# The exponentials of one attention unit in sixteen as a polynomial on VectorE and GpSimd, the rest in groups of three banks on ScalarE

## The edit

Units are taken in spans of 16 (four key tiles). The first 15 of a span are 5 groups of three banks for ScalarE; there is no group of four. The 16th, in a bank of its own (bank 6), is VectorE's and GpSimd's: VectorE scales and clamps the scores (1 instruction), GpSimd rounds them and builds the power of two as an integer (2 instructions), and VectorE takes the remainder and a polynomial of degree five in it, whose last step multiplies by the power of two (6 instructions, each waiting for the one ahead of it). The polynomial's leading factor is moved into the values and ones of those keys and heads. TensorE scores such a unit a span ahead, and its product comes in the second group of the span behind. In the first two spans of a block VectorE also does the evacuation, reciprocals and minimum of the block before, the reciprocals now in two halves. The number of matmuls is unchanged. The bulk of the diff (the second attention run, for inputs whose bound underflows, follows it alike):

```diff
-SIZES = (4, 3, 3, 3, 4, 3, 3, 3, 3, 3) * 4
-NGRP = len(SIZES)
-FIRST = tuple(sum(SIZES[:n]) for n in range(NGRP))
-RINGS = (0, 4, 7, 11)
-RING = 14
+SPAN = 16
+SIZE = 3
+GP = SPAN // SIZE
+NGRP = UNITS // SPAN * GP
+NPER = UNITS // SPAN
+OWN = 6
+RING = SPAN + 1
...
+LOG2E_4 = float(np.float32(0.25 / np.log(2.0)))
+ROUND = 12582912.0
+POW_HI = -0.0013276472454890609
+POW = (-753.212158203125, 522.086669921875, -180.93751525878906, 41.80864715576172, -7.2877349853515625)
...
+        own_z, own_t, own_e = (two([CH]) for _ in range(3))
+        own_r, own_m = take([CH]), take([CH])
...
+        OWN_OPS = 7
+        AGAIN_STEPS = NPER * OWN_OPS
+
+        def own_read(k):
+
+            return 1 if k == 0 else k * OWN_OPS - 5
+
+        def own_done(k):
+
+            return k * OWN_OPS + 8
...
+            def score(bank, t, h, par, j):
+
+                for c in range(P // VW):
+                    keys = slice(t * P + c * VW, t * P + (c + 1) * VW)
+                    mm = pe.matmul(ps[VW * c:VW * (c + 1), bank, :], k_sb[par][0:QKROWS, h, keys],
+                                   q_sb[j][0:QKROWS, h, :], start=True, stop=True)
+                return mm
+
             def scores(n, par, j):
 
-                for i in range(SIZES[n]):
-                    t, h = divmod(FIRST[n] + i, GH)
-                    for c in range(P // VW):
-                        keys = slice(t * P + c * VW, t * P + (c + 1) * VW)
-                        mm = pe.matmul(ps[VW * c:VW * (c + 1), bank_of(n) + i, :], k_sb[par][0:QKROWS, h, keys],
-                                       q_sb[j][0:QKROWS, h, :], start=True, stop=True)
+                for i, unit in enumerate(scored_units(n)):
+                    mm = score(bank_of(n) + i, *divmod(unit, GH), par, j)
                 mm.then_inc(sc_s, 1)
+
+            def own_scores(k, par, j):
+
+                score(OWN, own_tile(k), GH - 1, par, j).then_inc(own_sc, 1)
...
+            def next_own(k):
+
+                u, p = divmod(k, NPER)
+                if u == NG * NC:
+                    return
+                if p == 0:
+                    if u % NC == 0:
+                        pe.wait_ge(grp_in[u // NC % 2], (u // NC // 2 + 1) * 16 * (NPROD + 1))
+                    pe.wait_ge(q_in[u % 2], (u // 2 + 1) * Q_IN)
+                pe.wait_ge(own_step, own_read(k - 1))
+                own_scores(p, u // NC % 2, u % 2)
...
+                        k = u * NPER + n // GP
                         if u % NC == 0 and tile_of(n) >= KT1 and (n == 0 or tile_of(n - 1) < KT1):
                             pe.wait_ge(kv_rest_in[g % 2], (g // 2 + 1) * 16 * (NPROD + 1))
+                        if u == 0 and n == 0:
+                            own_scores(0, 0, 0)
+                        elif n % GP == 0:
+                            next_own(k + 1)
                         pe.wait_ge(exp_s, u * NGRP + (n - 1 + AHEAD))
                         scores(n, g % 2, j)
+                        if u == 0 and n == 0:
+                            next_own(1)
                         if n >= 2 or u >= 1:
                             owner = (u if n >= 2 else u - 1) // NC
                             for t in tiles_done(n - 2):
@@ -856,8 +927,10 @@
                                     if u % NC == 0:
                                         pe.wait_ge(v_in[g % 2], (g // 2 + 1) * 16)
                                     pe.wait_ge(o_s, u + 1)
+                                if t % GH == GH - 1:
+                                    pe.wait_ge(own_step, own_done(u * NPER + t // GH))
                                 products(owner % 2, t % KT)
...
-                    ring, bank = RINGS[n % 4], bank_of(n)
-                    act.activation(prob[:, ring:ring + SIZES[n], :], ps[:, bank:bank + SIZES[n], :],
+                    ring, bank = SIZE * (n % GP), bank_of(n)
+                    act.activation(prob[:, ring:ring + SIZE, :], ps[:, bank:bank + SIZE, :],
...
-                pool.memset(vst[j].rearrange("p s (h w) -> p s h w", w=VW)[:, :, :, 0:DK], 1.0).then_inc(one_s, 1)
+                pool.memset(vst[j].rearrange("p s (h w) -> p s h w", w=VW)[:, 0:ST - 1, :, 0:DK], 1.0).then_inc(one_s, 1)
+                last = vst[j][:, ST - 1, :].rearrange("p (g h w) -> p g h w", g=NG, h=GH)
+                pool.memset(last[:, :, 0:GH - 1, 0:DK], 1.0).then_inc(one_s, 1)
+                pool.memset(last[:, :, GH - 1, 0:DK], POW_HI).then_inc(one_s, 1)
...
+            def powers(step, count, i):
+
+                pool.wait_ge(own_step, step)
+                pool.tensor_scalar(own_t[i], own_z[i], ROUND, None, ALU.add).then_inc(own_pow, 1)
+                pool.wait_ge(own_pow, count + 1)
+                pool.tensor_scalar(own_e[i].bitcast(I32), own_t[i], 127.0 - ROUND, float(1 << 23), ALU.add, ALU.mult).then_inc(own_pow, 1)
+
+            for k in range(NG * NC * NPER):
+                powers(own_read(k), 2 * k, k % 2)
...
+            dve.tensor_scalar(bv_own[:], bv1.rearrange("p (g h d) -> p g h d", g=NG, h=GH)[:, :, GH - 1], POW_HI, None, ALU.mult).then_inc(sgn_s, 1)
...
-            def attention(run):
-                for g in range(NG):
-                    gg = run * NG + g
-                    with dve.Fori(0, NC) as qb:
-                        u = qb + gg * NC
-                        dve.wait_ge(pv_s, u * KT + (KT + 3))
-                        dve.wait_ge(o_out, u * (32 * GH) + 32 * GH)
-                        dve.tensor_copy(o_sb, ps[:, ACC, :]).then_inc(o_s, 1)
-                        dve.wait_ge(o_s, u + 2)
-
-                        dve.tensor_scalar(r_sb, o_sb, DEN_MIN, None, ALU.max).then_inc(r_s, 1)
-                        dve.wait_ge(r_s, u * 2 + 1)
-                        dve.reciprocal(r_sb, r_sb).then_inc(r_s, 1)
-                        if run == 0:
-                            dve.tensor_reduce(lowest[:, 1:2], o_sb, AX.X, ALU.min).then_inc(low_s, 1)
-                            dve.wait_ge(low_s, u * 2 + 1)
-                            dve.tensor_tensor(lowest[:, 0:1], lowest[:, 0:1], lowest[:, 1:2], ALU.min).then_inc(low_s, 1)
-                            dve.wait_ge(low_s, u * 2 + 2)
+            def own_exponent(i, scored):
+
+                dve.wait_ge(own_sc, scored)
+                dve.tensor_scalar(own_z[i], ps[:, OWN, :], LOG2E_4, -126.0, ALU.mult, ALU.max).then_inc(own_step, 1)
+
+            def own_power(step, i, power, free, between=None):
+
+                dve.wait_ge(own_pow, power - 1)
+                dve.scalar_tensor_tensor(own_r, own_t[i], ROUND, own_z[i], ALU.subtract, ALU.subtract).then_inc(own_step, 1)
+                src = own_r
+                for n in range(4):
+                    dve.wait_ge(own_step, step + (n + 1))
+                    dve.scalar_tensor_tensor(own_m, src, POW[4 - n], own_r, ALU.add, ALU.mult).then_inc(own_step, 1)
+                    src = own_m
+                    if n == 1 and between:
+                        between()
+                dve.wait_ge(own_pow, power)
+                if free is not None:
+                    dve.wait_ge(pv_s, free)
+                dve.wait_ge(own_step, step + 5)
+                dve.scalar_tensor_tensor(prob[:, SPAN - 1 + i, :], own_m, POW[0], own_e[i], ALU.add, ALU.mult).then_inc(own_step, 1)
+
+            def evacuate(u):
+
+                dve.wait_ge(pv_s, u * KT + (KT + 3))
+                dve.wait_ge(o_out, u * (32 * GH) + 32 * GH)
+                dve.tensor_copy(o_sb, ps[:, ACC, :]).then_inc(o_s, 1)
+
+            def first_reciprocals(u):
+
+                dve.wait_ge(o_s, u + 2)
+                dve.tensor_scalar(r_sb, o_sb, DEN_MIN, None, ALU.max).then_inc(r_s, 1)
+                dve.wait_ge(r_s, u * 3 + 1)
+                dve.reciprocal(r_sb[:, 0:CH // 2], r_sb[:, 0:CH // 2]).then_inc(r_s, 1)
+
+            def other_reciprocals(u):
+
+                dve.reciprocal(r_sb[:, CH // 2:CH], r_sb[:, CH // 2:CH]).then_inc(r_s, 1)
+
+            def smallest(u):
+
+                dve.tensor_reduce(lowest[:, 1:2], o_sb, AX.X, ALU.min).then_inc(low_s, 1)
+                dve.wait_ge(low_s, u * 2 + 1)
+                dve.tensor_tensor(lowest[:, 0:1], lowest[:, 0:1], lowest[:, 1:2], ALU.min).then_inc(low_s, 1)
+                dve.wait_ge(low_s, u * 2 + 2)
+
+            def straight_attention():
+
+                own_exponent(0, 1)
+                last = NG * NC * NPER - 1
+                for k in range(last + 1):
+                    u, p = divmod(k, NPER)
+                    if k < last:
+                        own_exponent((k + 1) % 2, k + 2)
+                    else:
+                        dve.wait_ge(own_step, own_done(k - 1))
+                        dve.sem_inc(own_step, 1)
+                    own_power(own_done(k) - 6, k % 2, 2 * k + 2, k * GH - 1 if k >= 2 else None,
+                              (lambda: evacuate(u - 1)) if p == 0 and u else None)
+                    if p == 0 and u:
+                        first_reciprocals(u - 1)
+                    if p == 1 and u:
```

(128 more changed lines are left out.)

## The program it belongs to

```python
q = split_heads(x @ Wq + bq); k = split_heads(x @ Wk + bk); v = split_heads(x @ Wv + bv)
q = _rope(q, pos_offset=0);   k = _rope(k, pos_offset=0)
scores = jnp.einsum('bhqd,bhkd->bhqk', q, k) / np.sqrt(D_K)   # 16 heads x 4096 x 4096
probs = jax.nn.softmax(scores, axis=-1)
attn = jnp.einsum('bhqk,bhkd->bhqd', probs, v)
out = attn.transpose(0, 2, 1, 3).reshape(B, S, D_MODEL) @ Wo + bo
```

## The kernel as it stood

| | before |
|---|---|
| time, median of 3 runs | 2893.67 us (2893.18 to 2896.02) |
| the profiled execution's own time | 2895.98 us |
| its span | 2894.2 us |
| PE (TensorE matmuls) busy | 2664.7 us, 92% |
| ACT (ScalarE) busy | 2051.5 us, 71% |
| DVE (VectorE) busy | 814.3 us, 28% |
| POOL (GpSimd) busy | 180.2 us, 6% |

### Profiler output for the unedited kernel

How to read it: one execution, slowest core, us unless ns; L and a number is a source line. 1 busy time by engine, 2 the same in 40 slices (tenths; PEclk the granted TensorE clock), 3 DMA queues, 4 the chain that set the end, 5 groups by cost and what they waited for, 6 DMA issues and landing times.

```text
span 2894.2 us, 60485 instructions
## 1 busy us (share of the span) xinstructions
PE 2664.7 (92%) x27180; PEld 1104.8 (38%) x27180; DVE 814.3 (28%) x1722; ACT 2051.5 (71%) x1545; POOL 180.2 (6%) x86
## 2 busy tenths in 40 slices
PE   6999787879797999999999999999999999999977
PEld 3555434333343333333333333333333333333336
DVE  4555667575755000100010001000100010001047
ACT  2222102020204999999999999999999999999951
POOL 2110103030303000000000000000000000000020
PEclk9999988888888999999999999999999999999989
DMA  3000103030306211211010102001211000000222
GB/s 119 30 29 30 44 8 117 15 124 8 109 8 125 54 20 22 45 33 18 12 28 18 33 19 49 11 11 20 44 23 33 18 18 14 11 11 17 96 78 73
DMA packets 101218, 115.17 MB, mean 40 GB/s; under 512 B 12553, under 2 KB 79379, under 8 KB 100883
## 3 DMA queue, kind: packets, MB, share of 16 engines
q1 hardware_dynamic: 99653, 110.21, 15.0%
q10 hardware_dynamic: 1302, 1.05, 0.1%
HBM read 68.78 MB, written 42.43 MB: 38 GB/s over the span
## 4 chain that ended last, share of the span: by engine, by line
PE 36%; ACT 26%; issue 25%; DVE 11%; DMA 0%; SPq 0%; DVEq 0%; ACTq 0%
ACT room L1042 24%; PE ps L806 9%; PE ps L813 7%; PE ps L593 7%; PE ps L737 6%; PE ps L666 2%; PE ps L574 2%; DVE room L1351 1%; PE ps L899 1%; ACT room L920 1%; PE ps L706 1%; DVE ln_stats L1129 1%; DVE room L1150 1%; DVE room L1404 1%; DVE room L1194 1%
## 5 line engine op out<-in xcount | busy, mean ns | idle before, releaser
L1042 ACT ACTIVATE room<-ps 128x1536 f32<-128x1536 f32 (+1 forms) x1280 | 1849.9, 1542 | 21.8 <-PE ps L806 21.8
L806 PE MATMUL ps<-room 99*32 99x512 bf16 x16384 | 1107.1, 380 | 48.8 <-DMA room<-shq 14.1
L813 PE MATMUL ps<-room 128*32 128x512 f32 x8192 | 1060.3, 593 | 9.5 <-DVE room L1404 8.4
L806 PEld LDWEIGHTS ps<-room 99*32 99x32 bf16 x16384 | 402.6, 95 | 1004.9 <-ACT room L1042 618.5
L1404 DVE COPY room<-ps 128x512 f32<-128x512 f32 x32 | 22.1, 691 | 1706.6 <-PE ps L813 1706.6
L920 ACT ACTIVATE room<-ps 128x1024 f32<-128x1024 f32 (+2 forms) x81 | 74.3, 932 | 563.5 <-PE ps L574 534.2
L593 PE MATMUL ps<-room 128*128 128x512 f32 x640 | 309.3, 641 | 37.1 <-DVE room L1287 17.4
L813 PEld LDWEIGHTS ps<-room 128*32 128x32 f32 x8192 | 245.0, 110 | 230.1 <-DVE room L1404 21.2
L737 PE MATMUL ps<-room 128*128 128x512 f32 x512 | 226.9, 600 | 8.0 <-DVE room L1336 8.0
L593 PEld LDWEIGHTS ps<-room 128*128 128x128 f32 x640 | 129.4, 207 | 201.3 <-issue 162.2
L574 PE MATMUL ps<-ident,room 128*128 128x128 f32 (+2 forms) x650 | 100.8, 307 | 89.7 <-DVE room L1150 48.1
(11 more groups left out here) (126 smaller groups left out, 1053.9 us busy)
## 6 DMA issues: line engine op xcount, KB each, us to landing
room<-q_parts SPq DMA_DIRECT2D x192, 64.0 KB
room<-k_parts SPq DMA_DIRECT2D x24, 384.0 KB
room<-in_L_attn_x SPq DMA_DIRECT2D x16, 512.0 KB, 4.0
v_scratch<-room SPq DMA_DIRECT2D x8, 1024.0 KB, 5.0
room<-v_scratch SPq DMA_DIRECT2D x8, 1024.0 KB, 9.5
attn_scratch<-room SPq DMA_DIRECT2D x256, 32.0 KB, 1.7
room<-attn_scratch SPq DMA_DIRECT2D x16, 512.0 KB, 7.3
k_parts<-room SPq DMA_DIRECT2D x48, 128.0 KB, 3.7
```

The costliest lines, as they stand in the source:

```text
L806: mm = pe.matmul(ps[VW * c:VW * (c + 1), bank_of(n) + i, :], k_sb[par][0:QKROWS, h, keys], q_sb[j][0:QKROWS, h, :], start=True, stop=True)
L813: mm = pe.matmul(ps[VW * h:VW * (h + 1), ACC, :], v_sb[par][:, t, h * VW:(h + 1) * VW], prob[:, place(t * GH + h), :], start=(t == 0), sto ...
L1042: act.activation(prob[:, ring:ring + SIZES[n], :], ps[:, bank:bank + SIZES[n], :], ACT.Exp, scale=DK ** -0.5).then_inc(exp_s, 1)
```

## Measured

The kernel now needs 1.2% less time.

| | before | after |
|---|---|---|
| time, median of 4 runs | 2893.91 us (2893.18 to 2896.02) | 2859.64 us (2858.70 to 2861.96) |
| span of the profiled execution | 2894.2 us | 2857.6 us |

The ratio is 0.9882, with a 95% interval of 0.9864 to 0.9899: 34.3 us faster.

The account below looks back on a forecast made before the run. ScalarE was taken to bound the attention before; after, TensorE's 6.88 us plus about 0.25 us for bank waits gives 7.13 us a span, 0.14 us less. Over 256 spans that saves 36 us: 2857 us, range 2795 to 2905 us.

Parts of the forecast that it names:

- a loop between TensorE and ScalarE: Between score groups without a product, exponentials (1.46 us) plus handovers outlast TensorE's 1.51 us of work, adding about 0.25 us a span.
- What ScalarE alone would give: Attention exponentials: five three-bank groups take 6.8 us a span, 0.47 us less, which over 256 spans would be 120 us.
- TensorE's floor: TensorE's unchanged attention work: 3.44 us of scores and 3.44 us of products, 6.88 us a span.
- the handovers: Passing banks between TensorE and ScalarE, there and back: some 0.3 us by estimate.
- VectorE and GpSimd off the path: Per span, VectorE under 6 us of 7.1; GpSimd's two instructions about 1.2 us each, latency hidden by scoring a span ahead.
- The rival: VectorE and GpSimd slow each other in SBUF: span 7.4 us, kernel about 2930 us; chance of any slower result 0.15.
- The tail: The kernel's end, a few us of VectorE's tail, hardly counts.

## Review

### Why the prediction was right

Forecast were 2857 us and 7.13 us for a span (16 units, five groups of scores, of which there are 256); measured were 2859.6 us and 7.13 us, against 7.28 us before. The gain comes from ScalarE, which set the pace of the kernel before (it stood idle for 11.0 us in 1475) and now has five three-bank exponentials for 16 units, instead of four of them and a four-bank one. What keeps the gain at 37 us is a loop between TensorE and ScalarE and, below it, TensorE's own work. Point by point:

- **What ScalarE alone would give.** The forecast took a three-bank exponential to cost 1.36 us, five of them 6.8 us against 7.27 us, worth 120 us in all. The trace of the kernel before bears out the 1.36 us: in 990 places the next exponential followed a three-bank one without a gap, and there it started 1.36 us after it on average. Of the 120 us, 37 us came. One slip: 5 x 1.442 is 7.21 us, while the 7.27 us used in the sum is the time of five groups with ScalarE's idle time at the ends of blocks. The sum was right to use 7.27, since that idle time went: before, ScalarE waited for scores for 21.8 us in 34 places of the whole attention, and after for 8.4 us in 3 places. So some 13 of the 37 us answer to the ends of blocks, a share that the forecast didn't name.
- **TensorE's floor.** Forecast were 6.88 us a span from pieces of 0.86 and 0.215 us. With VectorE's unit scored behind group 2 instead of ahead of group 0, the kernel ran on TensorE alone, at 6.92 us. Against the 6.8 us estimated for ScalarE, a pace that no run reached, this floor keeps back some 30 of the 120 us.
- **The main limit: a loop between TensorE and ScalarE.** The forecast said that where no product lies between two groups of scores, the exponentials (1.46 us) and the handovers outlast the 1.51 us of TensorE's work beside them, and add 0.25 us to a span. For the handovers it took 0.3 us, an estimate for which it gave no row; they are 0.27 us. The profile after shows this very loop: no product is issued between the scores of groups 2 and 3 of a span, and the scores of group 3 wait for the exponentials of group 1, 1.46 us and 0.27 us of handovers against 1.51 us, which is 0.22 us. Scoring VectorE's unit in that place, with no work added or taken away, brought the kernel from 2859.6 to 2805.5 us, so the loop keeps back 54 us. With 37 us gained and 30 us kept back by TensorE's floor the 120 us are about accounted for. Cutting ScalarE's work by 0.85 us a span, by leaving out the exponentials of one unit in each of two groups, gave 52 us where it shortened those of groups 1 and 2 (2807.8 us), and nothing in groups 3 and 4 (2859.8 us).
- **How exact the sum was.** The mechanism was right, but the agreement of 7.13 with 7.13 us is in part luck: the floor is 0.04 us longer than forecast and what the loop adds about 0.04 us shorter.
- **VectorE and GpSimd off the path.** Forecast were at most 0.745 us for each of VectorE's seven instructions and under 6 us of its work a span; its four middle steps took 0.83 us on average, and the window 1225 to 2660 us has 1185.97 us in 201 spans, 5.9 us. GpSimd's two instructions took 1.86 and 0.79 us against 1.2 us each. The rival, by which the two slow each other until VectorE's seven average 0.95 us and a span takes 7.4 us, did not come: they averaged 0.77 us, VectorE waited for TensorE for 191.5 us of that window, and halving the width of its four middle steps left the time at 2858.9 us.
- **The tail** was forecast as hardly counting; what follows the start of the last exponential grew by 3.1 us, from 108.8 to 111.9 us. Of this 2.7 us lie ahead of the first addition that GpSimd makes behind the attention, which began 13.4 us after that exponential's start instead of 10.7 us. Why is open.

A busy share could not have told this. TensorE's matmuls were busy for 99.3% of the window after and ScalarE for 98.4%, and yet 54 us could be had without taking work from either. The Trainium skill, "Perfetto Trace Analysis", in the note at its head, calls matmul busy time a bad metric for how close a kernel is to roofline, because matmuls are pipelined. The trace agrees: twelve score matmuls last 0.82 us while the work behind them starts after 0.65 us, so of the 0.22 us in a span for which TensorE starts nothing new, all but 0.05 us count as busy (9.8 us idle in 201 spans). The waits of TensorE's weight loads mislead in the other way: in the kernel after they waited 445.9 us of 1435 for ScalarE, in the one of 2805.5 us they waited 456.3 us of 1375, and there these waits cost nothing, since the matmuls ahead of them kept TensorE busy for all of the 1375 us.

### What to carry to other kernels

Where two engines hand buffers to and fro, compare at each buffer the work that one engine has until it needs the buffer back with the other's work plus both handovers; the least favourable place can make the period longer than either engine's total. When both totals come close to the period, move small pieces of independent work into that place before cutting work anywhere. And while such a loop sets the period, what is cut counts only if it lies in the loop: the same 0.85 us of ScalarE's work was worth 52 us in one place and nothing in another.

### What the runs showed of the hardware

- GpSimd took 1.86 us to add a constant to 128x512 f32 values, but 0.79 us for an add and a multiply of as many with an int32 result. The one addition of 256 that had no instruction of VectorE beside it took 1.50 us. When VectorE's steps beside them had half the width, the addition still took 1.86 us and the other instruction 0.71 us (median). No run isolated the cause of the difference between the two.
- VectorE's four polynomial steps have one shape, yet in most spans the first and third took 0.98 us and the second and fourth 0.69 us (mean 0.83 us); at half the width the mean was 0.56 us, 266 ns less. The first lies beside GpSimd's addition for all of its time, but the second too lies beside GpSimd's work for 0.6 of its 0.69 us, so overlap alone does not sort the long from the short. The cause is open.
- Of the 0.27 us of the two handovers between TensorE and ScalarE only 0.06 us are gaps: from the end of an exponential to the first score passed 0.04 us, from the last score's end to the exponential 0.02 us. Most of the rest is the 0.17 us from the point where TensorE could start its next work to the end of the last of twelve score matmuls.
